# A recurrent attention and FFN kernel: LayerNorm a sequence and a half ahead, the transpose of x in another bank, y on GpSimd

## The edit

1. Statistics, scale, shift and normalised x of sequence s+2 are formed in sequence s (statistics at the end of tile 1 on VectorE, the rest in tile 2) instead of those of s+1 in tile 0. Sequence 1 is still done in tile 0 of sequence 0.
2. x is transposed into `MI` for all sequences (it was `BK[0]`), so TensorE waits for the FFN's product to be read (`ffn_ready`) before it; the gate products z, which reuse `MI`, wait for the low part of x; the increment of tile 1 no longer waits for `xhi_ready`.
3. The low part of x reads the transposed x from PSUM instead of from its copy in SBUF, and stands at the start of tile 2 on VectorE, ahead of p_q.
4. y = x + sg is added by GpSimd in tile 0, between the low part of v' and the 1 + exp of the FFN, instead of by VectorE at the end of tile 0.
5. In tile 0 on ScalarE both copies of v' stand ahead of the two activations of the FFN's key.

```diff
--- before.py
+++ after.py
@@ -255,9 +255,6 @@
         def p_at(i):
             return (4, 5, 8, 9)[i]
 
-        def xT_bank(s):
-            return BK[0] if s > 0 else MI
-
         def turn_banks(g):
 
             if g == NSEQ * NT - 2:
@@ -386,11 +383,11 @@
             def xT_stage(s, par):
                 pe.wait_ge(xn_ready, s + 1)
                 for j in range(NT):
-                    last = pe.transpose(xT_bank(s)[:, j * P:(j + 1) * P], xn[par][:, j, :], ident[:, :])
+                    last = pe.transpose(MI[:, j * P:(j + 1) * P], xn[par][:, j, :], ident[:, :])
                 last.then_inc(xT_filled, 1)
 
             def z_stage(s, par):
-                pe.wait_ge(xhi_ready, s + 1)
+                pe.wait_ge(xlo_ready, s + 1)
                 for j in range(NT):
                     last = pe.matmul(MI[:, j * H:(j + 1) * H], xT[par][:, 1 + j * P:1 + (j + 1) * P],
                                      small_wT[:, 3 * D:3 * D + H], start=True, stop=True)
@@ -487,8 +484,6 @@
                     pe.wait_ge(xnlo_ready, s + 1)
                 if half == 1:
                     pe.wait_ge(factorsT_ready, s * NT + j + 2)
-                elif j == 1 and s + 1 < NSEQ:
-                    pe.wait_ge(xhi_ready, s + 2)
                 pe.wait_ge(vlo_ready, s * 6 + 2 * j + half + 1)
                 cols = slice(half * BANK, (half + 1) * BANK)
                 pe.matmul(BK[half][:, :], xn_hi[:, j, :], v_hi[:, cols], start=True, stop=False)
@@ -558,7 +553,6 @@
                     if j == 1:
                         v_stage(s)
                     if j == 2 and not last_s:
-                        pe.wait_ge(ffn_ready, s + 1)
                         z_stage(s + 1, 1 - par)
                     if nxt:
                         project(np_, nj, job(s, j, 3), (3,))
@@ -581,7 +575,7 @@
                     if j == 0:
                         r_stage(s)
                     if j == 1 and not last_s:
-                        pe.wait_ge(state_ready, s * 6 + 1)
+                        pe.wait_ge(ffn_ready, s + 1)
                         xT_stage(s + 1, 1 - par)
                     for half in range(2):
                         if makes_p:
@@ -627,6 +621,8 @@
 
             def xn_stage(s, par):
                 act.wait_ge(shift_ready, s + 1)
+                need(act, xnlo_ready, s - 1)
+                need(act, xT_filled, s - 1)
                 for j in range(NT):
                     last = act.activation(xn[par][:, j, :], xs[par][:, j, :], ACT.Identity, bias=shift[:, j:j + 1],
                                           scale=rstd[:, j:j + 1])
@@ -638,8 +634,8 @@
 
             def xT_stage(s, par):
                 act.wait_ge(xT_filled, s + 1)
-                act.activation(xT[par][:, 1:1 + T], xT_bank(s)[:, :], ACT.Copy).then_inc(xT_ready, 1)
-                act.activation(xT_hi[par][:, :], xT_bank(s)[:, :], ACT.Copy).then_inc(xhi_ready, 1)
+                act.activation(xT[par][:, 1:1 + T], MI[:, :], ACT.Copy).then_inc(xT_ready, 1)
+                act.activation(xT_hi[par][:, :], MI[:, :], ACT.Copy).then_inc(xhi_ready, 1)
 
             def xn_hi_stage(s, par):
                 act.wait_ge(xn_ready, s + 1)
@@ -764,8 +760,10 @@
                         xn_hi_stage(s + 1, 1 - par)
                     if nxt:
                         squares(nb, job(s, j, 0), 2)
-                    if j == 0 and not last_s:
-                        norm_stage(s + 1)
+                    if (s, j) == (0, 0):
+                        norm_stage(1)
+                    if j == 2 and s + 2 < NSEQ:
+                        norm_stage(s + 2)
                     if j == 2 and not last_s:
                         mix_stage(s + 1, 1 - par)
                     if nxt:
@@ -789,16 +787,18 @@
                         v_stage(nb, job(s, j, v_at(s, j)), 0, g)
                     if j == 0:
                         factorsT_stage(nb, g + 2)
-                        if not last_s:
-                            xn_stage(s + 1, 1 - par)
+                    if (s, j) == (0, 0):
+                        xn_stage(1, 1)
+                    if j == 2 and s + 2 < NSEQ:
+                        xn_stage(s + 2, par)
                     act.wait_ge(shifted_ready, g + 1)
                     act.activation(own[j % 2][:, :, :], own[j % 2][:, :, :], ACT.Exp, scale=SCALE)\
                         .then_inc(exp_ready, 1)
-                    if j == 0:
-                        k_stage(s)
                     if nxt:
                         for i in range(1 if j in V_BEFORE_EXP else 0, 2):
                             v_stage(nb, job(s, j, v_at(s, j)), i, g)
+                    if j == 0:
+                        k_stage(s)
                     if j == 1:
                         f_stage(s)
                     if makes_p:
@@ -818,8 +818,10 @@
             for b in range(2):
                 dve.memset(xT[b][:, 0:1], 0.0)
 
-            def norm_stats(s, par, loads):
-                dve.wait_ge(x_in[par], loads)
+            def norm_stats(s):
+                par = s % 2
+                dve.wait_ge(x_in[par], (s // 2 + 1) * 16)
+                need(dve, shift_ready, s)
                 for j in range(NT):
                     last = dve.bn_stats(stats[:, j, :], xs[par][:, j, :])
                 last.then_inc(stats_done, 1)
@@ -837,7 +839,7 @@
 
             def xlo_stage(s, par):
                 dve.wait_ge(xhi_ready, s + 1)
-                dve.tensor_tensor(xT_lo[par][:, :], xT[par][:, 1:1 + T], xT_hi[par][:, :].bitcast(F32),
+                dve.tensor_tensor(xT_lo[par][:, :], MI[:, :], xT_hi[par][:, :].bitcast(F32),
                                   ALU.subtract).then_inc(xlo_ready, 1)
 
             def mix_stage(s, par):
@@ -924,7 +926,7 @@
                 last.then_inc(state_ready, 1)
 
             y_flat = y[:, :, :].rearrange("p j d -> p (j d)")
-            norm_stats(0, 0, 16)
+            norm_stats(0)
             shift_stage(0)
 
             dve.memset(log_g[:, :, :, :], 0.0)
@@ -960,6 +962,8 @@
                     g = s * NT + j
                     b = j % 2
                     nxt = not (last_s and j == NT - 1)
+                    if j == 2 and not last_s:
+                        xlo_stage(s + 1, 1 - par)
                     if j == 0:
                         dve.wait_ge(proj_read, H + 4 if first else job(s - 1, NT - 1, p_at(3)) + 1)
                     dve.wait_ge(factors_in, g * 16 + 16)
@@ -971,17 +975,18 @@
                     if j == 0 and not first:
                         dve.wait_ge(av_done, g)
                         dve.wait_ge(g_ready, s)
+                        need(dve, y_ready, s - 1)
                         dve.tensor_tensor(sg[:, :], OUT[:, :], g_act[1 - par][:, :], ALU.mult).then_inc(sg_ready, 1)
-                    if j == 0:
-                        if not last_s:
-                            norm_stats(s + 1, 1 - par, x_loads(s, par))
-                            shift_stage(s + 1)
+                    if (s, j) == (0, 0):
+                        norm_stats(1)
+                        shift_stage(1)
+                    if j == 2 and s + 2 < NSEQ:
+                        shift_stage(s + 2)
                     if j == 1:
                         r_stage(s, 1)
                         v_stage(s)
                     if j == 2:
                         if not last_s:
-                            xlo_stage(s + 1, 1 - par)
                             z_stage(s + 1)
                         f_stage(s, 0)
                     if j == 3:
@@ -1024,21 +1029,14 @@
                         state_update(s, j, 0)
                     if j < NT - 1:
                         state_update(s, j, 1)
-                    if j == 0 and not first:
-                        dve.wait_ge(sg_ready, s)
-                        dve.wait_ge(residual_in, s * 16)
-                        dve.tensor_tensor(y_flat, sg[:, :], y_flat, ALU.add)\
-                            .then_inc(y_ready, 1)
+                    if j == 1 and s + 2 < NSEQ:
+                        norm_stats(s + 2)
                     if j == 0:
                         r_stage(s, 0)
                     if j == 3:
                         if not nxt:
                             f_stage(s, 1)
                         silu_stage(s, par)
-
-            def x_loads(s, par):
-
-                return s * 8 + (16 if par == 0 else 24)
 
             def over(v):
                 return v[:, :].rearrange("p (h o) -> p h o", o=1).broadcast_to([P, H, CH])
@@ -1080,6 +1078,13 @@
                 pool.wait_ge(xnhi_ready, s + 1)
                 pool.tensor_tensor(xn_lo[:, :, :], xn[par][:, :, :], xn_hi[:, :, :].bitcast(F32), ALU.subtract)\
                     .then_inc(xnlo_ready, 1)
+
+            y_flat = y[:, :, :].rearrange("p j d -> p (j d)")
+
+            def y_stage(s):
+                pool.wait_ge(sg_ready, s + 1)
+                pool.wait_ge(residual_in, (s + 1) * 16)
```

(3 more changed lines are left out.)

## What the kernel has to compute

```
xn = layernorm(x)                                  # (16, 512, 128)
q, k, v = heads(xn @ Wq.T), heads(xn @ Wk.T), heads(xn @ Wv.T)     # 8 heads of 128, chunks of 64
g = sigmoid(xn @ Wg.T + bg);  q = rms_norm(q) * qk_gain;  k = rms_norm(k)
attn = softmax(where(tril, q @ k.T / sqrt(128), -inf))             # inside each chunk
y_in = attn @ v;  kv = k.T @ v;  gamma = exp(sum(log(g)))          # per chunk
y_cross = q @ state;  state = state * gamma + kv                   # scan over the chunks
s = (y_in + y_cross) @ Wo.T
xr, xk = mu_r*xn + (1-mu_r)*xn_prev, mu_k*xn + (1-mu_k)*xn_prev
ffn = sigmoid(xr @ Wr.T) * (relu(xk @ Wkf.T)**2 @ Wvf.T)
out = x + s * silu(ffn)
```

## The kernel as it stood

| | |
|---|---|
| time, median of 3 runs | 968.94 us (968.74 to 971.11) |
| the profiled execution | 971.35 us, span 969.6 us |
| TensorE matmul busy | 916.9 us (95%) |
| VectorE busy | 863.8 us (89%) |
| ScalarE busy | 741.1 us (76%) |
| GpSimd busy | 602.6 us (62%) |
| granted TensorE clock, mean | 0.996 of full speed |
| chain that ended last | PE 55%; DVE 27%; ACT 11%; issue 4%; POOL 2% |

### Profiler output for the unedited kernel

The page is one execution under the profiler, slowest core; times in us unless marked ns, Lnnn a source line. Parts: engine busy times, 40 slices in busy tenths (PEclk is TensorE's granted clock), DMA queues, the critical chain, the costliest instruction groups (busy, mean ns, idle before and its releaser), DMA issues.

```text
span 969.6 us, 17944 instructions
## 1 busy us (share of the span) xinstructions
PE 916.9 (95%) x5820; PEld 777.4 (80%) x5820; DVE 863.8 (89%) x1378; ACT 741.1 (76%) x3105; POOL 602.6 (62%) x511
## 2 busy tenths in 40 slices
PE   6899999999999999999999999999999999999996
PEld 5588787888888788787887888888887887878885
DVE  5798998989989898998989989899898989989896
ACT  5777878788787877778788787887878778787771
POOL 1485666757567485665757567485674856567583
PEclk9999999999999999999999999999999999999998
DMA  4212313213222222313213222122313213122131
GB/s 117 101 54 88 121 45 121 89 45 121 88 78 88 89 77 88 114 53 110 98 46 120 67 98 88 64 102 88 109 56 110 75 69 121 48 107 88 45 110 55
DMA packets 41004, 83.67 MB, mean 86 GB/s; under 512 B 3528, under 2 KB 32592, under 8 KB 32720
## 3 DMA queue, kind: packets, MB, share of 16 engines
q1 hardware_dynamic: 40912, 82.53, 24.1%
HBM read 77.80 MB, written 4.72 MB: 85 GB/s over the span
## 4 chain that ended last, share of the span: by engine, by line
PE 55%; DVE 27%; ACT 11%; issue 4%; POOL 2%; DMA 1%; POOLq 0%; ACTq 0%; DVEq 0%
PE PJ L429 25%; PE OUT L472 9%; PE SC L573 7%; PE OUT L480 6%; DVE r_sig L871 5%; PE SC L460 5%; ACT vp L715 3%; POOL att L1147 2%; ACT xn L631 2%; DVE p_q L968 2%; DVE own L1010 2%; DVE total L1017 2%; DVE woT L920 2%; ACT wqk_in L701 2%; DVE own L998 1%
## 5 line engine op out<-in xcount | busy, mean ns | idle before, releaser
L701 ACT ACTIVATE wqk_in<-PJ 128x128 f32<-128x128 f32 x1008 | 266.1, 293 | 13.4 <-PE PJ L429 11.9
L701 ACT ACTIVATION_READ_ACCUMULATOR wqk_in<-PJ 128x1 f32 x1008 | 225.8, 225 | 0.0
L1147 POOL TENSOR_TENSOR att<-own,inv_total 64x512 f32<-64x512 f32 x64 | 94.9, 1483 | 184.6 <-DVE inv_total L1019 184.6
L429 PE MATMUL PJ<-w_hi,xT_hi 128*128 128x512 f32 x384 | 180.2, 469 | 13.9 <-ACT vp L715 12.9
L429 PE MATMUL PJ<-w_lo,xT_hi 128*128 128x512 f32 x384 | 151.7, 395 | 0.0
L429 PE MATMUL PJ<-w_hi,xT_lo 128*128 128x512 f32 x384 | 151.6, 395 | 0.0
L1114 POOL TENSOR_TENSOR wo_in<-p_q,q_decay 128x512 f32<-128x512 f32 x96 | 123.2, 1301 | 32.7 <-DVE p_q L968 32.7
L1125 POOL TENSOR_TENSOR v_lo<-wv_in,v_hi 128x512 fp32r<-128x512 f32 x96 | 123.5, 1307 | 18.8 <-ACT v_hi L653 18.8
L1104 POOL TENSOR_TENSOR wv_in<-vp,v_scale 128x512 f32<-128x512 f32 x96 | 125.3, 1324 | 11.1 <-ACT vp L715 7.4
L968 DVE TENSOR_TENSOR p_q<-p_raw,factors 128x512 f32<-128x512 f32 x128 | 117.7, 960 | 15.9 <-DMA factors<-factors_hbm 13.0
L472 PEld LDWEIGHTS OUT<-vp,attT 128*128 128x128 f32 x1024 | 125.2, 193 | 6.6 <-DVE sg L1052 1.2
(11 more groups left out here) (155 smaller groups left out, 1934.8 us busy)
## 6 DMA issues: line engine op xcount, KB each, us to landing
factors<-factors_hbm SPq DMA_DIRECT2D x64, 1024.0 KB, 4.6
xs<-in_x SPq DMA_DIRECT2D x16, 256.0 KB, 4.8
y<-in_x SPq DMA_DIRECT2D x16, 256.0 KB, 2.8
out<-y SPq DMA_DIRECT2D x15, 256.0 KB, 2.3
factors_hbm<-factorsT SPq DMA_DIRECT2D x64, 8.0 KB, 1.3
wqk_in<-in_Wq SPq DMA_DIRECT2D x1, 512.0 KB, 4.5
wqk_in<-in_Wk SPq DMA_DIRECT2D x1, 512.0 KB, 4.4
wo_in<-in_Wo SPq DMA_DIRECT2D x1, 512.0 KB, 5.0
```

The source lines that it names most:

```text
L429: last = pe.matmul(pb[:, :], lhsT, rhs, start=(i == 0), stop=(i == len(hi_lo_pairs) - 1))
L701: last = act.activation(dst[:, k * HB + i, 0:D], PJ[k % 2][:, i * D:(i + 1) * D], ACT.Square, accum_out=ssq[b][:, k * HB + i:k * HB + i + 1])
L1147: pool.tensor_tensor(att[b][CH:P, :, CH:P], own[b][CH:P, :, :], inv_total[b][CH:P, :].rearrange("p (h o) -> p h o", o=1) .broadcast_to([CH ...
```

## Expected

TensorE was taken to set the pace, about 60 us a sequence, with 33 us of its waits as ceiling. Net 1.15 us over 15 to 16 sequences, about 18 us, gave 951 us, range 940 to 962.

## On the chip

Run time went up by 2.2%.

The changed kernel takes 992.44 us (median of 4 runs, 988.91 to 992.82), the kernel before 969.92 us beside it. The ratio is 1.0224, 95% interval 1.0196 to 1.0253: 2.2% slower, where faster by 1.9% was forecast. The profiled execution has a span of 990.3 us, at a granted clock of 0.995.

A forecast was written before the change was run, and what follows sets the result against it.

The forecast's parts named there:

- the 0.3 us given back: Tiles 1 and 2: moved statistics and 1.6 us of xn, ahead of tile 2's exponential and p_q, cost 0.3 us a sequence.
- some slack: Tiles 1 and 2: ScalarE and VectorE can absorb part, not all, of the moved statistics and 1.6 us of xn.
- 1.2 us a sequence at the end of tile 1's softmax: Gain from taking LayerNorm and y out of tile 0, where TensorE's wait of about 1 us for att stands.
- net of 1.15: Whole change: 1.15 us gained a sequence over 15 to 16 sequences, about 18 us.
- The wait of 0.80 us for v' ahead of tile 1: Moving k copies behind v' frees the bank for the projection that waited 0.80 us; some overlaps tile 1's 1 us.
- the shorter low part: Low part of x, read from PSUM instead of SBUF, should cost about 0.69 us instead of 1.47.
- The strongest way to slower: Tile 2: statistics, low part ahead of p_q, x's transpose awaiting FFN; TensorE stalling 1.5 us a sequence beyond gains gives 980.

## Looking back

### Why the prediction was wrong

**Main cause: a wait of VectorE that the prediction never priced.** The change puts the shift of sequence s+2 in VectorE's stream in tile 2, ahead of the gates, the FFN's sigmoid and the softmax. It needs rstd from ScalarE, and there rstd stands behind twelve squares, the copies of att and v_hi. VectorE stood 1.98 us at this instruction in a typical sequence, and its idle time before shift rose from 11.4 us (in tile 0) to 29.7 us over the run. Counted from TensorE's transposes of att in tile 2, the gates' first operation on VectorE started after 6.49 us instead of 4.38. The softmax, exponential and v' copies of tile 2 came late by about as much; TensorE's wait for v' there went from 0.19 to 1.63 us. Forming rstd about 2 us earlier on ScalarE, with VectorE's order untouched, gave 971.15 us, 0.9974 of the kernel before; moving only the shift behind the FFN's first reciprocal gave 971.55 us, 0.9993. The changed kernel is at 1.0224. Either move alone removes the loss, and with either the gates start after 4.38 us again.

**The step that failed first is the 0.3 us given back.** The prediction held that the moved statistics and xn find "some slack" in tile 2. It asked whether the engines had idle time there, not what each moved instruction waits for. xn did fit: ScalarE still idles 1.87 us ahead of the exponential, and with xn moved behind the v' copies the kernel took 1000.17 us with the same v' wait. The shift did not: from its transposes of att to the gate product tile 2 took 15.96 us in the mean instead of 13.94, so 2.02 us came back instead of 0.3.

**The gain in tiles 0 and 1 was half of what was counted.** The prediction counted 1.2 us a sequence at the end of tile 1's softmax, mostly from the LayerNorm and y. Its net of 1.15 also holds 0.25 us that it gives no working for, since 1.2 less 0.3 is 0.9. In six of thirteen sequences the transposes of att in tile 2 came 1.07 us earlier, in five 0.6, in two later than before: 0.61 us in the mean. The wait of 0.80 us for v' ahead of tile 1 went, as forecast, but a wait of 0.57 us for att took its place (it was 0.08). So a mean sequence lost 1.42 us, where 1.15 were to be gained. Of the two terms the 0.3 weighs more: with 2.02 put in its place alone the prediction's sum comes to about 978 us, slower than before; with 0.61 in place of the 1.2 alone it comes to 960 us, near the upper end of its range.

**The rest of the change was overrated.** With the LayerNorm back in tile 0 and all else changed the kernel took 972.28 us, 0.9998 of before. Two effects stand against what y and the shorter low part bring; the first is read from the trace of that run, the second was also run alone. First, y on GpSimd is not free: in that kernel VectorE's shift stands beside it and rose from 185 to 906 ns. Second, y is ready earlier, so its 256 KB store runs beside the load of the factors for tile 1 and lands after 5.8 us instead of 2.3, and that load took 5.18 us in the median instead of 4.26; with the shift late as well, holding that store back moved the ratio from 0.9993 to 0.9946, about 0.5%. With y back on VectorE in the changed kernel the ratio was 1.0223, as without it: what the loads gained and the 0.68 us of y on VectorE balance.

**What stays of tile 2.** With the shift late and the store of y held back, tile 2 of a typical sequence takes 14.49 us, 0.55 more than before. The gates start on time there, but VectorE needs longer behind them: with the shift late alone, 4.17 us from the gates' first operation to the softmax's first (413.55 to 417.72), it was 3.31 (357.78 to 361.09). These lines are from the kernel before and from the one with the shift late:

```profile
358.00 0.19 DVE L856 SCALAR_TENSOR_TENSOR z_neg<-zb 128x32 f32<-128x32 f32 x1
358.11 1.27 DVE L881 TENSOR_SCALAR f_exp<-f_exp 128x512 f32<-128x512 f32 x1
```

```profile
413.77 0.76 DVE L858 SCALAR_TENSOR_TENSOR z_neg<-zb 128x32 f32<-128x32 f32 x1
414.45 1.55 DVE L883 TENSOR_SCALAR f_exp<-f_exp 128x512 f32<-128x512 f32 x1
```

The two are 0.85 us longer together; they now fall beside GpSimd's decay of p_q and its v_lo. Most of this is not the LayerNorm's: with the LayerNorm back in tile 0 a typical tile 2 still takes 14.28 us, and the two take 605 and 1531 ns in the mean, where they took 308 and 1110. So 0.34 of the 0.55 us comes with the other parts of the change. Which of them brings it, and whether GpSimd's work beside the two operations is the reason, no run shows; the overlap is read from the traces.

**The strongest way to slower named the place and not the mechanism.** The prediction's case for 980 us was a stall in tile 2 through the statistics and the low part ahead of p_q, or through x's transpose waiting for the FFN. That transpose waited 2.0 us in the whole run, and statistics and low part still stand ahead of p_q in both kernels in which the move of the shift or of rstd alone removed the 2.2%.

### What to carry to other kernels

Before moving a chain that hops between engines (statistics, rstd, shift, xn), look at each hop: what stands ahead of its producer in the other stream, and what stands behind its consumer in its own. A tiny operation at the head of an in-order stream costs the whole wait for its input; put the producer earlier or the consumer later, and check the two streams against each other in time. When work moves to an engine that has time, look also at what it triggers: here an earlier store met a load that VectorE waited for. And measure a gain over all sequences: the best ones here gained 1.07 us, the mean 0.61.

### What the runs showed of the hardware

VectorE operations of a few elements took over 1 us beside GpSimd's. In the changed kernel shift (128 x 4) took 1.17 us and z_neg (128 x 32) 1.14 us, with a shortest of 164 and 191 ns in the same run. GpSimd's two v_lo subtractions, together from 425.12 to 427.64 us, cover both; shift ends at 426.41, 0.02 us after the first v_lo, and z_neg at 427.69, 0.05 us after the second. The same 0.02 and 0.05 us stand in all the sequences after the first that have both. VectorE's products of the scores with the factors, one operand in PSUM, kept their length in all kernels (427 to 428 ns in the mean for the second half). The Trainium skill, page "SBUF — State Buffer", section "Who interferes with whom", says that a VectorE instruction with two SBUF inputs contends with a GpSimd instruction that reads SBUF, that the pair of ports they share is an exclusive lock, and that the order of issue decides who blocks. The trace agrees: shift and z_neg have two SBUF inputs, each starts after a v_lo that reads SBUF (0.12 and 0.19 us) and ends with it. By the same section of the Trainium skill a VectorE instruction with at most one SBUF input, outside the modes that use both ports, does not contend. The low part of x now reads one input from PSUM: it fell from 1471 to 661 ns, and took 0.66 us at 421.23 in the middle of a GpSimd operation.

The 1 + exp of the FFN (128 x 512, one input) was not steady either: 0.41 us right behind v_lo in the changed kernel, 1.27 us in the kernel before and 1.55 us beside v_lo with the shift late.

The store of y and the load of the factors (1 MB) slowed each other: the store took 5.8 us to landing when issued 0.8 us behind the load, with the 256 KB load of x between the two, and 2.3 us when it waited for the factors to land. With the shift late in both, tile 1's load of the factors took 5.29 us in the median with the early store and 4.76 with the store held back.
